# A reciprocal on VectorE exchanged for exp(-ln) on ScalarE and one Newton step, in the WKV recurrence of a four-layer kernel

**Profile.** The page is one execution under the profiler, slowest core; times in us unless marked ns, Lnnn a source line. Parts: engine busy times, 40 slices in busy tenths (PEclk is TensorE's granted clock), DMA queues, the critical chain, the costliest instruction groups (busy, mean ns, idle before and its releaser), DMA issues.

```text
span 998.4 us, 17163 instructions
## 1 busy us (share of the span) xinstructions
PE 855.2 (86%) x6369; PEld 530.3 (53%) x6369; DVE 677.4 (68%) x1405; ACT 520.3 (52%) x840; POOL 326.1 (33%) x258
## 2 busy tenths in 40 slices
PE   5978999957457877888888999889899899999997
PEld 3434656544335666565544555555455556565654
DVE  7995889779956777175345489668776657744444
ACT  4713345454336787155668743563556785433332
POOL 2631334321674555303035671102354335100000
PEclk9987999988768999797989999999999999999999
DMA  8974344210247786422023453111455345433332
GB/s 273 330 261 123 106 121 128 76 61 2 96 154 248 217 247 204 140 81 65 2 62 98 131 186 96 48 49 33 137 180 164 123 128 164 153 96 106 101 97 88
DMA packets 60207, 129.12 MB, mean 129 GB/s; under 512 B 9283, under 2 KB 25041, under 8 KB 60130
## 3 DMA queue, kind: packets, MB, share of 16 engines
q1 hardware_dynamic: 55522, 119.17, 38.6%
q0 software_dynamic: 4608, 8.94, 2.4%
HBM read 83.95 MB, written 48.27 MB: 132 GB/s over the span
## 4 chain that ended last, share of the span: by engine, by line
PE 45%; DVE 18%; issue 15%; ACT 10%; POOL 7%; DMA 5%; SPq 1%; POOLq 0%; ACTq 0%; DVEq 0%
PE ps L1462 18%; PE ps L1478 8%; DMA arena<-seats 4%; POOL seats L745 3%; PE ps L1830 2%; DVE x L2319 2%; PE ps L1549 1%; PE ps L1816 1%; PE ps L1750 1%; POOL arena L704 1%; PE ps L1405 1%; ACT arena L1306 1%; DVE ctx_sb L2303 1%; POOL W L764 1%; PE ps L1366 1%
## 5 line engine op out<-in xcount | busy, mean ns | idle before, releaser
L1462 PE MATMUL ps<-turned_buf,W 128*128 128x512 f16 x576 | 135.3, 385 | 2.3 <-POOL W L767 1.4
L1462 PE MATMUL ps<-turned_buf,wb 128*128 128x512 f16 x576 | 134.0, 382 | 2.5 <-DVE ctx_sb L2303 2.0
L2303 DVE SCALAR_TENSOR_TENSOR ctx_sb<-ps,ctx_sb 128x512 f32<-128x512 f32 x96 | 66.2, 689 | 100.1 <-PE ps L1462 72.5
L2310 DVE TENSOR_TENSOR ctxT<-ctx_sb,ctxT 128x512 f16<-128x512 f32 x96 | 70.4, 733 | 65.0 <-ACT ctxT L1026 64.5
L764 POOL TENSOR_SCALAR W<-W 128x768 f32<-128x768 f32 x32 | 69.3, 2165 | 130.1 <-ACT wb L1038 68.3
L1026 ACT ACTIVATE ctxT<-ctx_sb 128x512 f16<-128x512 f32 x96 | 60.2, 627 | 93.7 <-DVE ctx_sb L2303 93.6
L1018 ACT ACTIVATE ctx_sb<-ps 128x512 f32<-128x512 f32 x96 | 57.2, 596 | 91.1 <-PE ps L1462 90.9
L1462 PEld LDWEIGHTS ps<-turned_buf,W 128*128 128x128 f16 x576 | 56.0, 100 | 65.2 <-issue 6.8
L1462 PEld LDWEIGHTS ps<-turned_buf,wb 128*128 128x128 f16 x576 | 55.7, 99 | 63.6 <-DVE ctx_sb L2303 3.5
L1405 PE MATMUL ps<-turned_buf,W 128*128 128x512 f16 x360 | 86.6, 394 | 2.5 <-issue 2.5
L752 POOL DMA_INDIRECT slots<-arena x64 | 62.9, 983 | 50.2 <-ACT arena L1089 37.2
(11 more groups left out here) (413 smaller groups left out, 1705.7 us busy)
## 6 DMA issues: line engine op xcount, KB each, us to landing
W<-in_w SPq DMA_DIRECT2D x77, 384.0 KB, 3.7
seats<-k_st SPq DMA_DIRECT2D x8, 1152.0 KB, 10.9
arena<-seats SPq DMA_DIRECT2D x32, 288.0 KB
kept<-W SPq DMA_DIRECT2D x24, 384.0 KB, 4.1
kept<-wb SPq DMA_DIRECT2D x24, 384.0 KB, 4.3
W<-kept SPq DMA_DIRECT2D x24, 384.0 KB, 3.0
wb<-kept SPq DMA_DIRECT2D x24, 384.0 KB
wb<-in_w SPq DMA_DIRECT2D x18, 384.0 KB, 10.5
```

Source lines behind the costliest of these rows:

```text
L1462: last = nc.tensor.matmul(bank(4 + n), w4[k % 4][:, w, n * D + c * P:n * D + (c + 1) * P], x16[:, i, c, half * HALF:(half + 1) * HALF], st ...
L2303: nc.vector.scalar_tensor_tensor(h_g[:, g % 2, :], bank(5), 1.0 / WSCALE, h_s[:, g % 2, :], ALU.mult, ALU.mult).then_inc(sem("gated"), 1)
L2310: nc.vector.tensor_tensor(h_16[:, g % 2, 1, :], h_g[:, g % 2, :], h_16[:, g % 2, 0, :], ALU.subtract)\
```

**Starting point.**

| | before |
|---|---|
| median of 3 runs | 1001.01 us (1001.0 to 1003.0) |
| span of the profiled execution | 998.4 us |
| PE busy | 855.2 us (86%) |
| DVE busy | 677.4 us (68%) |
| ACT busy | 520.3 us (52%) |
| POOL busy | 326.1 us (33%) |

**Computes.**

```python
def step(carry, kv_t):
    aa, bb, pp = carry
    kt, vt = kv_t
    ww = u + kt
    q = jnp.maximum(pp, ww)
    e1 = jnp.exp(pp - q)
    e2 = jnp.exp(ww - q)
    y_t = (e1 * aa + e2 * vt) / (e1 * bb + e2)
    ww2 = pp + w
    q2 = jnp.maximum(ww2, kt)
    e1b = jnp.exp(ww2 - q2)
    e2b = jnp.exp(kt - q2)
    return (e1b * aa + e2b * vt, e1b * bb + e2b, q2), y_t
...
x = x + jnp.tanh(g_xattn[0]) * wkv(layernorm(x), ctx)      # _L0_xattn_ref
x = x + jnp.tanh(g_ffn[0]) * ffn(layernorm(x))             # _L0_ffn_ref
...
```

**Change tried.** The reciprocal on DVE is left out. When a block's denominator `den` is there, ACT takes its logarithm and the exponential of minus that, into the memory that held `e2b`; DVE refines the guess g by one Newton step (err = den x g, then (err - 2) x g, and the sign goes into the last product). The refinement and the last product stand in a second loop over the blocks, behind both blocks' scans. On ACT the guess of block 0 stands at the end of step 3 of its loop, that of block 1 at the end of step 5. The places of the transposes in PE's loop are as before.

```diff
+        wk_guess = [wk_e[:, c, 1, :] for c in range(KD)]
...
+        GUESS_AT = (3, 5)
         WKV_TURN_AT = (4, 6)
...
             def numerator(c):
...
-                pool.wait_ge(sem("wkv_aa"), c + 1)
+                pool.wait_ge(sem("wkv_parts"), 2 * c + 1)
...
+            def wkv_guess(c):
+
+                act.wait_ge(sem("wkv_parts"), 2 * c + 2)
+                guess = wk_guess[c]
+                nc.scalar.activation(guess, wk_d[c][:, 0, :], ACT.Ln).then_inc(sem("wkv_relu"), 1)
+                act.wait_ge(sem("wkv_relu"), 2 * KD + c + 1)
+                nc.scalar.activation(guess, guess, ACT.Exp, scale=-1.0).then_inc(sem("wkv_exp"), 1)
...
                 if b < len(EXPS_AT):
                     wkv_exp(*EXPS_AT[b])
+                if b in GUESS_AT:
+                    wkv_guess(GUESS_AT.index(b))
...
                     nc.vector.tensor_tensor_scan(wk_aa[:, 1:LW + 1], e1b, wk_ev[c][:, 0, :], 0.0, ALU.mult, ALU.add)\
-                        .then_inc(sem("wkv_aa"), 1)
-                    dve.wait_ge(sem("wkv_aa"), c + 1)
+                        .then_inc(sem("wkv_parts"), 1)
+                    dve.wait_ge(sem("wkv_parts"), 2 * c + 1)
                     dve.wait_ge(sem("wkv_exp"), 2 * c + 2)
                     link(nc.vector.tensor_tensor(den, e1, wk_bb[:, 0:LW], ALU.mult))
-                    link(nc.vector.tensor_tensor(den, den, e2, ALU.add))
-                    link(nc.vector.reciprocal(den, den))
-
+                    nc.vector.tensor_tensor(den, den, e2, ALU.add).then_inc(sem("wkv_parts"), 1)
+                    dve.wait_ge(sem("wkv_parts"), 2 * c + 2)
+                for c in range(KD):
+                    err, num, den, guess = wk_e[:, c, 0, :], wk_d[c][:, 1, :], wk_d[c][:, 0, :], wk_guess[c]
+                    dve.wait_ge(sem("wkv_exp"), 2 * KD + c + 1)
+                    link(nc.vector.tensor_tensor(err, den, guess, ALU.mult))
+                    link(nc.vector.scalar_tensor_tensor(guess, err, 2.0, guess, ALU.subtract, ALU.mult))
                     dve.wait_ge(sem("wkv_num"), c + 1)
-                    nc.vector.tensor_tensor(wk_k[:, c, :, :].rearrange("p b s -> p (b s)"), den, num, ALU.mult)\
+                    nc.vector.scalar_tensor_tensor(wk_k[:, c, :, :].rearrange("p b s -> p (b s)"), guess, -1.0, num, ALU.mult, ALU.mult)\
                         .then_inc(sem("wkv_y"), 1)
```

**After the run.** The kernel now needs 1.1% more time.

The changed kernel takes 1013.63 us (median of 4 runs, 1010.78 to 1015.48) against 1001.98 us before (4 runs, 1001.0 to 1003.0): a ratio of 1.0112, with a 95% interval of 1.0088 to 1.0135, so about 11.7 us slower. The span of the profiled execution goes from 998.4 to 1010.5 us. DVE's busy time falls from 677.4 to 672.8 us and ACT's rises from 520.3 to 529.7 us; DVE does less work and the kernel is slower.

The account below looks back on a forecast made before the run. DVE's recurrence sets the end up to 65 us. 58.5 + 8.4, logarithm and exponential at 1.0 each, and 3.8 for three DVE passes give 72.7; with allowances near 75, about 10 us lost: 1011 us, between 1005.5 and 1015.5.

Parts of the forecast that it names:

- Work saved on DVE: On DVE, two reciprocals of 6.60 us go and four passes near 1.23 us come; by work alone about 8 us saved.
- Block 1's scans earlier, but against POOL: On DVE, block 1's scans start earlier but POOL's products fall among them and slow them; denominator near 53.5 us.
- Block 0's product near 58.5 us: On DVE, block 0's product, ready at 46.4 us before, stands behind block 1's denominator and comes near 58.5 us.
- Steps 5 and 6 after block 0's transpose: In PE's program, steps 5 and 6 filled PE's wait before; now they follow block 0's transpose, run at 46.53 us before.
- Guess for block 1 behind step 5's fold copy: On ACT, block 1's guess follows step 5's fold copy, which ended 8.36 us after block 0's transpose began before the change.
- Table loads: On ACT, possible table loads add one to two us, as much as PE's slow transposes with the next products.
- Block 1's transpose near 75 us: On PE, block 1's transpose starts near 75 us instead of 64.88, about 10 us lost.
- both allowances: Added to 72.7 us: one to two us for PE's slow transposes and next products, as much again for possible table loads.
- Nothing gives it back: Between block 1's transpose and the first experts, nothing recovers the delay of about 10 us.
- The strongest way to not slower: POOL hardly disturbs scans; first experts' waits for weights or POOL absorb a few us: 1000.5 us; chances 0.03 faster, 0.04 same.

**Why the prediction was right in direction and size, and what it mis-sized.**

The main cause of the 11.7 us is the order of the work more than its amount. DVE's product for block 0 was moved behind block 1's denominator; PE's transpose of block 0 kept its place ahead of steps 5 and 6 of PE's loop; and ACT's guess for block 1 was put behind the fold copy of step 5, with which ACT takes that step's weight product out of PSUM. So PE waited 12.24 us, did steps 5 and 6 only then, and waited again for 4.57 us. With block 0's transpose moved behind step 6 and all else as in the change, the kernel is 0.29% (0.04 to 0.54%) slower than before, instead of 1.12% (0.88 to 1.35%). With the reciprocal kept and the order alone changed, it is 0.72% (0.40 to 1.03%) slower. With block 1's guess moved ahead of step 5, the last gate and up tile of the first experts lags 5.0 us behind that of the kernel before instead of 12.1. These shares overlap and do not add up.

- **Work saved on DVE (about 8 us forecast): forecast too large; it did not shorten the time, as forecast.** Two reciprocals of 6.60 us went, and four passes came, which took 3.27, 1.23, 1.24 and 1.23 us: 6.2 us saved. The first ran beside a sum on POOL. Other passes grew as well, so that DVE's busy time fell by 4.6 us only. None of it shortened the path to the first experts.
- **Block 1's scans earlier, but against POOL (denominator forecast near 53.5 us): held, 53.37 us.** Beside the reciprocal a product on POOL had taken 2.00 us; the scan now in its place, from 39.01 us, took 4.36 us, while POOL's sum ran from 37.96 to 41.20. A scan of the same shape took 2.28 us with POOL idle. The Trainium skill ("SBUF — State Buffer", section "SBUF: two separate sides") calls the port pair that a two-input DVE operation shares with GpSimd an exclusive lock; the trace agrees, since the scan ended 2.17 us after POOL's sum, and POOL's next product then took 4.01 us instead of 2.01.
- **Block 0's product near 58.5 us: held, 59.22 us,** 0.7 us late.
- **Steps 5 and 6 after block 0's transpose, which waits for its product: held.** They ran from 61.03 to 73.33 us. With the reciprocal kept and the order alone changed, PE waited 14.31 us for block 0, and none at all for block 1, so that these steps alone set the time.
- **Guess for block 1 behind step 5's fold copy: held.** That copy ended 10.0 us after block 0's transpose began, and 8.4 before; the difference is PE's half clock after its wait, for which the forecast had added one to two microseconds. With the guess one step earlier, block 1's product started 15 us earlier, but the second transpose only 4.8, as steps 5 and 6 took over.
- **Table loads: mis-sized.** The forecast had one to two microseconds; two loads of 1.28 us stood on the chain, 2.56 us. With a Relu in place of the logarithm there is no load, and the lag at the last tile of the first experts falls from 12.1 to 8.2 us; by the trace 2.5 us of that come from the loads, and the rest from PE's clock behind a second wait of 1.86 instead of 4.57 us. The Trainium skill ("ScalarE: Activation LUTs", section "Table sets: the hidden batching unit") has a set with both exponential and logarithm, so that one load would do for the pair. Here the trace shows two loads for each guess, one ahead of the logarithm and one ahead of the exponential; the measurement decides.
- **Block 1's transpose near 75 us, 10 us late: mis-sized by 2.9 us.** It started at 77.89 us, 13.0 us late. The forecast's own terms come to 72.7 us and, with both allowances, to 74.7 to 76.7; it took the lower end. Block 0's product 0.7 us later than forecast, 1.6 us for the clock and 2.6 us for the table loads bring the 72.7 us to the measured start within 0.3 us.
- **"Nothing gives it back": held up to the first experts, missed in them.** The delay even grew from 13.0 us at block 1's transpose to 13.9 at the first experts' transposes. But 1.8 us came back by the last tile of the first experts, which the forecast did not have; 1.6 of it is those transposes at full clock (1.94 instead of 3.58 us). This partly cancels the delay that was forecast too small, so that the closeness of 1011 us to the measured 1013.63 is in part luck.
- **The strongest way to not slower (POOL hardly disturbs the scans, the first experts absorb the delay): did not happen.** POOL and the scans did disturb each other (4.36 us, above), and the last tile of the first experts began 12.1 us late.

One step was not in the forecast and lies hidden in the change: block 0's guess holds ACT for 4.7 us ahead of step 4's copies, for which PE's step 5 waits. In the changed kernel PE is waiting for block 0 in that time anyway; with block 0's transpose moved behind step 6, it shows as a wait of 3.90 us, and the 0.29% that remain are read as this from the trace. With the reciprocal kept and no guess, the second of these copies started at 45.16 us, against 49.91. No run took the first guess out of the kernel with the moved transpose to confirm it.

**What to carry to other kernels.**

When a loop is split so that all first halves come before all second halves, look at who consumes the first result, and at what stands behind that consumer in its own engine's program: here some 12 us of PE's work (steps 5 and 6) waited behind one transpose. Move the consumer's place together with the producer's. And a piece of work put on an idle engine counts not only by its length but by its place in that engine's queue: the guess took 4.7 us, but came 16 us after its input was ready.

**What the runs showed of the hardware that was not expected.**

PE's granted clock was at half (0.50) after waits of 12.24, 4.57 and 3.54 us in front of the transposes, which then took 1.97 us, and still at full after a wait of 1.86 us, where they took 1.10. The products behind them differed as well, 2.71 us after the long wait and 3.62 after the shorter one in the same run, and with a Relu in place of the logarithm 3.62 after a wait of 12.24; what decides between these was not tried. A logarithm followed by an exponential cost two table loads of 1.28 us a time, and the activations stood right behind the loads (69.30 + 1.28, then 70.59), with nothing further between them.
